# One-hot matrices on ScalarE, and another order of TensorE's step, in a graph attention loop

## What was changed

`mark`, which makes the one-hot matrices, moves from VectorE to ScalarE. In place of one comparison it takes four activations |count - dst| (one for each window, with the negated destination as bias) into a new tile `off`, and one activation max(0, 1 - off) over the four windows. The window table holds the negated destinations for it. `hot` has five buffers in place of four, four groups are marked ahead, and TensorE's step is now: spread of group g + 2, scatter of three windows, transposes of group g + 3, mixer, scatter of the fourth window; before it was transposes of group g + 2, scatter of three, spread of group g + 2, mixer, scatter of the fourth.

```diff
-                dve.tensor_copy(win["dst"][:], ps_dst[:])
+                dve.tensor_scalar(win["less"][:], ps_dst[:], -1.0, None, ALU.mult)
...
-        self.hot = m.sb("hot", [128, 4, GW, 128])
+        self.hot = m.sb("hot", [128, 5, GW, 128])
+        self.off = m.sb("off", [128, GW, 128])
...
     def turn_hot(self, pe, g):
-        pe.wait_ge(self.hot_ready, g + 1)
+        pe.wait_ge(self.hot_ready, 2 * g + 2)
...
-    def mark(self, dve, g):
-        full = [128, GW, 128]
-        dve.tensor_tensor(self.hot[:, g % 4, :, :], self.c["count"][:, 0:128].unsqueeze(1).to_broadcast(full),
-                          self.column("dst", g).unsqueeze(2).to_broadcast(full), ALU.is_equal).then_inc(self.hot_ready, 1)
+    def mark(self, act, g):
+
+        less, ones = self.column("less", g), self.c["ones"]
+        if g >= 5:
+            act.wait_ge(self.scattered, (g - 4) * GW)
+        if g >= 1:
+            act.wait_ge(self.hot_ready, 2 * g)
+        for j in range(GW):
+            last = act.activation(self.off[:, j, :], self.c["count"][:], ACT.Abs, bias=less[:, j:j + 1])
+        last.then_inc(self.hot_ready, 1)
+        act.wait_ge(self.hot_ready, 2 * g + 1)
+        act.activation(self.hot[:, g % 5, :, :], self.off[:], ACT.Relu, bias=ones[:, 0:1], scale=-1.0
+                       ).then_inc(self.hot_ready, 1)
...
             edges.spread_dst(pe, 1)
+            edges.turn_hot(pe, 2)
             for g in range(NG):
                 if g + 2 < NG:
-                    edges.turn_hot(pe, g + 2)
+                    edges.spread_dst(pe, g + 2)
                 edges.scatter(pe, g, range(3))
-                if g + 2 < NG:
-                    edges.spread_dst(pe, g + 2)
+                if g + 3 < NG:
+                    edges.turn_hot(pe, g + 3)
                 mix.on_tensor(pe, g)
                 edges.scatter(pe, g, [3])
...
         def _(act):
+            for g in range(4):
+                edges.mark(act, g)
             edges.take_hot_t(act, 0)
             edges.raise_own(act)
             edges.take_hot_t(act, 1)
+            edges.take_hot_t(act, 2)
             edges.raise_logits(act, 0)
             for g in range(NG):
-                if g + 2 < NG:
-                    edges.take_hot_t(act, g + 2)
                 if g + 1 < NG:
                     edges.raise_logits(act, g + 1)
+                if g + 4 < NG:
+                    edges.mark(act, g + 4)
+                if g + 3 < NG:
+                    edges.take_hot_t(act, g + 3)
                 mix.on_scalar(act, g)
...
-            edges.mark(dve, 0)
-            edges.mark(dve, 1)
             edges.bound(dve, mix.banks[:, 2, :], mix.banks[:, 1, :])
             mix.make_kv(dve)
-            edges.mark(dve, 2)
...
-                if g + 3 < NG:
-                    edges.mark(dve, g + 3)
```

More of the change, by code:

```diff
@@ L732, in turn_hot @@
     def turn_hot(self, pe, g):
-        pe.wait_ge(self.hot_ready, g + 1)
+        pe.wait_ge(self.hot_ready, 2 * g + 2)
         for j in range(GW):
-            last = pe.transpose(self.ps_t[:, j, :], self.hot[:, g % 4, j, :], self.c["ident"][:])
+            last = pe.transpose(self.ps_t[:, j, :], self.hot[:, g % 5, j, :], self.c["ident"][:])
         last.then_inc(self.hot_turned, 1)
@@ L756, in scatter @@
                 pe.wait_ge(self.added, n - 2)
-            pe.matmul(self.ps_m[:, n % 3, 0:wide], self.hot[:, g % 4, j, :], self.got[:, g % self.ring, j, 0:wide],
+            pe.matmul(self.ps_m[:, n % 3, 0:wide], self.hot[:, g % 5, j, :], self.got[:, g % self.ring, j, 0:wide],
                       start=True, stop=True).then_inc(self.scattered, 1)
@@ L2311, in build_program @@
         ends = keep.sb("ends", [128, NT + 1])
-        win = {"src": keep.sb("win_src", [128, WG, 128], I32), "dst": keep.sb("win_dst", [128, WG, 128]),
+        win = {"src": keep.sb("win_src", [128, WG, 128], I32), "less": keep.sb("win_less", [128, WG, 128]),
                "bucket": keep.sb("win_bucket", [1, WG, 128], I32)}
```

## The computation

```python
h = jnp.einsum('nf,fhd->nhd', x, W)
a_src = jnp.sum(h * att_src, axis=-1)
a_dst = jnp.sum(h * att_dst, axis=-1)
e = jax.nn.leaky_relu(a_src[src] + a_dst[dst], NEG_SLOPE)
e_max = jax.ops.segment_max(e, dst, num_segments=N)
e_exp = jnp.exp(e - e_max[dst])
denom = jax.ops.segment_sum(e_exp, dst, num_segments=N)
alpha = e_exp / (denom[dst] + 1e-16)
msg = h[src] * alpha[:, :, None]
out = jax.ops.segment_sum(msg, dst, num_segments=N)
```

## Baseline

| what | before |
|---|---|
| median of 3 runs | 2812.56 us (2800.66 to 2812.97) |
| the profiled execution: time, span | 2804.92 us, 2803.2 us |
| TensorE busy (matmul) | 1882.8 us, 67% |
| VectorE busy | 1502.8 us, 54% |
| GpSimd busy | 1287.0 us, 46% |
| ScalarE busy | 567.1 us, 20% |
| comparison for `hot` on VectorE (x208) | 141.8 us, 683 ns each |
| gathers of source rows on GpSimd (x832) | 870.6 us, 1046 ns each |

### Profiler output for the unedited kernel

How to read it: one execution, slowest core, us unless ns; L and a number is a source line. 1 busy time by engine, 2 the same in 40 slices (tenths; PEclk the granted TensorE clock), 3 DMA queues, 4 the chain that set the end, 5 groups by cost and what they waited for, 6 DMA issues and landing times. The chain is left out here.

```text
span 2803.2 us, 34524 instructions
## 1 busy us (share of the span) xinstructions
PE 1882.8 (67%) x8587; PEld 1368.2 (49%) x8588; DVE 1502.8 (54%) x4156; ACT 567.1 (20%) x1454; POOL 1287.0 (46%) x1406
## 2 busy tenths in 40 slices
PE   0795667667662449999992089668888886045980
PEld 0464445455451437666762045456666665044660
DVE  4446787777778143333333334776777776534221
ACT  0431222212120201111110133122222221131220
POOL 0326776776673001111113642576777775212435
PEclk9997898998896559999996599889999998555555
DMA  2003333333330531111112211333333332125333
GB/s 80 28 27 102 103 92 88 94 86 94 85 93 13 180 129 32 32 34 34 32 32 74 57 38 45 107 102 91 93 95 96 88 103 76 48 68 137 93 82 92
DMA packets 120926, 215.27 MB, mean 77 GB/s; under 512 B 27471, under 2 KB 85191, under 8 KB 120558
## 3 DMA queue, kind: packets, MB, share of 16 engines
q0 software_dynamic: 55248, 139.51, 19.0%
q1 hardware_dynamic: 65566, 74.44, 8.5%
HBM read 179.21 MB, written 34.58 MB: 76 GB/s over the span
## 5 line engine op out<-in xcount | busy, mean ns | idle before, releaser
L721 POOL DMA_INDIRECT b_got<-source_rows,win_src x832 | 870.6, 1046 | 393.3 <-issue 217.1
L757 PE MATMUL b_ps_m<-b_got,b_hot 128*128 128x264 f32 (+1 forms) x1664 | 532.6, 449 | 339.3 <-DVE b_got L843 260.9
L757 PEld LDWEIGHTS b_ps_m<-b_got,b_hot 128*128 128x128 f32 x1664 | 322.3, 212 | 453.8 <-DVE b_got L843 312.7
L853 DVE TENSOR_TENSOR l_acc<-l_acc,b_ps_m 125x264 f32 (+1 forms) x832 | 351.9, 423 | 79.9 <-issue 58.0
L762 ACT CAST b_hot_t<-b_ps_t 128x512 bf16<-128x512 f32 x208 | 121.9, 586 | 965.0 <-PE b_ps_t L735 965.0
L843 DVE TENSOR_TENSOR b_got<-b_got 128x1024 f32<-128x1024 f32 x208 | 253.2, 1217 | 0.0
L1887 POOL COPY x_idx<-f_token 128x1 int32 (+1 forms) x115 | 21.1, 183 | 420.1 <-PE x_ps_x L1945 320.4
L1953 PE MATMUL x_ps_h<-f_w,x_xt 128*128 x448 | 203.2, 596 | 0.6 <-ACT x_xt L2000 0.6
L1971 PE MATMUL x_ps_y<-f_w,x_ht 128*128 x896 | 202.8, 379 | 1.1 <-DVE x_ht L2024 1.1
L2031 DVE TENSOR_TENSOR x_y<-x_ps_y,f_b 128x256 f32<-128x256 f32 x56 | 23.8, 424 | 301.5 <-PE x_ps_y L1971 301.5
L830 DVE TENSOR_REDUCE b_dst_sum<-b_ps_d 128x64 f32<-128x192 f32 (+1 forms) x208 | 63.9, 307 | 223.2 <-PE b_ps_d L746 223.2
(11 more groups left out here) (297 smaller groups left out, 3093.6 us busy)
## 6 DMA issues: line engine op xcount, KB each, us to landing
f_w<-in_L_ffn_W SPq DMA_DIRECT2D x16, 1024.0 KB, 12.5
results<-x_y SPq DMA_DIRECT2D x112, 128.0 KB, 1.7
b_got<-source_rows,win_src POOLq DMA_INDIRECT x832, 2.8
f_b<-in_L_ffn_b SPq DMA_DIRECT2D x1, 4096.0 KB, 21.3
normed_rows<-g_xs SPq DMA_DIRECT2D x10, 375.0 KB
source_rows<-p_row SPq DMA_DIRECT2D x25, 132.8 KB
source_rows<-p_row SPq DMA_DIRECT2D x25, 128.9 KB
x<-in_x SPq DMA_DIRECT2D x1, 3125.0 KB
```

The costliest lines, as they stand in the source:

```text
L721: pool.indirect_dma_start(out=self.got[:, r, j, :], out_offset=None, in_=self.rows, in_offset=bass.IndirectOffsetOnAxis(ap=src[:, j:j + 1] ...
L757: pe.matmul(self.ps_m[:, n % 3, 0:wide], self.hot[:, g % 4, j, :], self.got[:, g % self.ring, j, 0:wide], start=True, stop=True).then_inc( ...
L853: dve.tensor_tensor(at, at, self.ps_m[0:P, n % 3:n % 3 + 1, 0:D + self.heads], ALU.add).then_inc(self.added, 1)
```

## Expected

Once the spread's wait went, GpSimd's gathers were to bound the kernel, its scatter waits capping the gain: -97 + 8 (late start) + 12 (mixer) + 10 (stretched gathers) = -67 us, about 2745 us, range 2700 to 2795 us.

## Measured

Change in run time: -1.2%.

The changed kernel takes 2774.18 us, median of 4 runs (2770.86 to 2776.15), against 2811.43 us of the kernel before: a ratio of 0.988, 95% interval 0.9853 to 0.9906. The profiled execution's span is 2774.4 us against 2803.2 us, 28.8 us less.

A forecast was written before the change was run, and what follows sets the result against it.

The forecast's parts named there:

- The comparison fills a wait and is worth little by itself: First edge stage, VectorE: the 0.69 us comparison sits inside 0.85 us of idling before the spread's reduction, so is worth little alone.
- The reordering takes the wait for the spread away: TensorE's spread ahead of the scatter needs no weighing, freeing VectorE's 122.2 us wait in the first stage, over 1 us a group.
- GpSimd's gathers come next, and its waits for the scatter, 53 us and 43 us, bound the gain: Both edge stages: GpSimd's gathers limit next, so its scatter waits, 53.3 and 43.3 us, cap the gain at about -97 us.
- The cost at the mixer, 0.3 us in some 40 groups, 12 us: TensorE's mixer matmuls follow four transposes instead of the spread, about 0.3 us later; VectorE waits in some 40 groups, +12 us.
- the way to slower that the prediction named: Mixer waits replace spread waits and GpSimd's waits stay: 2882 us; chance of slower by over 0.5% was 0.05.
- the added 2 us of work: ScalarE's four small activations and a large one, an estimated 2 us a group, fit its 5.43 us idle before a cast.
- The late start, 8 us: Four groups marked ahead of the first cast add perhaps 4 us a stage, +8 us in the sum.
- gathers stretched by the weighing, 10 us: GpSimd's gathers, lengthened where they collide with VectorE's weighing, may take back another 10 us.
- ScalarE's added load: Follow-up rival, second stage: ScalarE's new 2 us a group holds the mixer up; without it 620 us or less; no chance given.
- TensorE's granted clock: Follow-up rival, second stage: low clock lengthens the scatter; kept busy, about 625 us, kernel 2745 us; no chance given.

## Looking back

### Why the prediction was right and where it missed

The prediction was 2745 us, 2700 to 2795 us, faster by 67 us; the kernel takes 2774.18 us, faster by 37 us. The direction and the range held; the forecast gain was 1.8 times the measured one. That the time fell within the range owes something to luck: the first edge stage gained more than the wait that was to bound it, and the second, which was to gain too, lost 38 us.

- **The comparison fills a wait and is worth little by itself: right.** With the one-hot matrices on ScalarE but TensorE's old order, the kernel took 2828.26 us, 0.64% slower than before, and VectorE's wait for the spread (TensorE's matmuls that bring the destinations' scores to the edges) grew by 64 us in the second edge stage, where the comparison had taken 71 us. With the comparison on VectorE and only the new order, it took 2773.8 us, the same as the whole change.
- **The reordering takes the wait for the spread away: right.** The spread of destination scores, put ahead of the scatter, no longer waits for the weighing. VectorE's wait for it fell from 122.2 us to 0.6 us in the first stage, and from 101.0 us to 0.4 us in the second.
- **GpSimd's gathers come next, and its waits for the scatter, 53 us and 43 us, bound the gain: right in kind in the first stage, with the bound too low.** This wait fell there from 53.3 to 9.7 us, VectorE now waits 29.1 us for gathered rows, and the stage takes 583 to 587 us in every kernel with the new order, wherever the one-hot matrices are made. It gained 67 us, more than the bound, though only 44 us came from this wait: the gathers themselves became 9 us shorter (1039 ns in the mean in place of 1060 ns), the mixer's work on GpSimd between them with its wait took 9 us less, and the last add followed the last gather by 16.4 us in place of 27.4 us, against 5 us more of issue.
- **The cost at the mixer, 0.3 us in some 40 groups, 12 us: this is the term that was far too small.** The second stage lost 37.6 us in place of gaining up to 43 us; VectorE's waits for the mixer rose there from 10.6 to 152.7 us. So the way to slower that the prediction named, waits at the mixer in place of those at the spread, is what this stage showed, where the forecast had given it 12 us. The prediction saw only that TensorE's mixer matmuls come four transposes later. It took ScalarE's part as settled because the added 2 us of work fit into its idle time. That work does fit (1.26 + 0.72 us a group, and taking it off ScalarE in the changed kernel changed nothing); what didn't fit was ScalarE's order. The cast of the transposed matrices stood early in each step; with the transposes behind the scatter it waits for the weighing, and the mixer's copies and PSUM releases, which stand behind it in ScalarE's program, wait with it. In the first stage VectorE's waits for the mixer rose as well, from 12.5 to 85.3 us, but not through this order: with ScalarE's mixer work moved ahead of the cast they were still 84.8 us, and that stage stayed as long, since the gathers set it.
- **The late start, 8 us, and gathers stretched by the weighing, 10 us: neither came.** The first add starts 16.0 us after the first gather in the first stage, 18.1 us before the change; over both stages the mean gather took 1044 ns against 1046 ns, though in the second alone it rose from 1033 to 1049 ns, 7 us in all.

The main cause of the measured outcome is thus the order of the steps, in both directions. TensorE's new order took the spread out of the chain, and the first stage became 67 us shorter; the same order put ScalarE's mixer work behind a cast that waits for the transposes, and the second became 38 us longer. That ScalarE's order is the cause of the loss was shown by a swap of two lines: with ScalarE's mixer work ahead of the cast, and nothing else changed, the kernel took 2726.87 us, and the second stage fell from 657.7 to 607.5 us. Two rivals were put to the test and fell. ScalarE's added load: with the comparison back on VectorE the second stage still took 656.5 us. TensorE's granted clock, 0.88 of full speed in the second stage after and 0.94 before: after the swap it was 0.91, still below that of before, and the stage was 12.6 us shorter than before; with six spare matmuls a group it rose to 0.98, and the kernel took 2774.66 us. As these matmuls put work between spread and scatter, what the clock by itself would give back is not shown.

With the swap made and the comparison back on VectorE, so that apart from the fifth buffer and the fourth group marked ahead only the orders differ from the kernel before, the kernel took 2715.77 us, the shortest time of all. Moving the one-hot matrices to ScalarE thus had no part in the gain; with the mixer ahead of the cast it cost some 8 us of the second stage (607.5 us against 599.6 us, one execution of each).

Open is through which of ScalarE's steps the second stage grew by 17 us in the old order with marks on ScalarE, and how much of the 54.3 us that VectorE waits for the mixer's attention even after the swap is owed to the transposes between scatter and mixer; neither was isolated. An order with both the transposes and the spread ahead of the scatter was not measured.

### What to carry to other kernels

Where every engine runs a fixed program, moving a producer on one engine also moves its consumer's place in time on another, and everything that stands behind the consumer there; before such a move, follow the consumer's program and ask what would have to wait behind it. An operation that sits in a wait, as the comparison did here, costs next to nothing where it is, so work out first what ends the wait, and move that. A small change of the whole time can be two large ones: compare stage by stage before looking for one cause.

### What the runs showed of the hardware

A gather on GpSimd that starts within VectorE's weighing is held up until that has ended. A weighing and two gathers of the kernel after in the timeline:

```profile
1929.74 1.22 DVE L853 TENSOR_TENSOR b_got<-b_got 128x1024 f32<-128x1024 f32 x1
1929.92 1.87 POOL L722 DMA_INDIRECT b_got<-source_rows,win_src  x1 [0.30 <-issue]
...
1932.10 0.96 POOL L722 DMA_INDIRECT b_got<-source_rows,win_src  x1 [0.30 <-issue]
```
